# Moving the next block's stack behind the products, and the weights' waits to their first use

## Chip, cores and metric

The kernel runs on one core of a Trainium2 chip. The metric is the device time of one execution in microseconds. The kernel before takes 236.96 us, the median of 3 runs (236.66 to 237.45).

## The reference, cut to what matters

A recommendation tower: rows of 39 embedding tables are looked up for 512 samples, two layers multiply every field with every other field, and a small network stands at the end.

```python
e = stack([tbl_f[ids[:, f]] for f in range(39)], axis=1)     # 512 x 39 x 16
x0 = h = e
for W in (W0, W1):                                           # 128 outputs each
    h = einsum('bfd,bqd,hfq->bhd', x0, h, W.reshape(128, 39, -1))
    outs.append(h)
z = sum(concatenate(outs, axis=1), axis=2)                   # 512 x 256
h = maximum(concatenate([z, dense_ctx], axis=1) @ W_top1 + b_top1, 0)
h = maximum(h @ W_top2 + b_top2, 0)
y = h @ W_top3
```

## The kernel before

The 512 samples go in 16 blocks of 32 samples (512 columns: 32 samples by 16 dimensions), and 4 blocks make a chunk of 128 samples for the part behind them. Each engine has its own program, written out by hand in order, with semaphores between them. Nothing is scheduled: what stands behind a wait in an engine's program waits too. `early_step(0)` handles block 0, `step(n)` block n for 1 to 15, and `last_step` the end. Below, "step n" is `step(n)`.

A block n passes these stations:

- GpSimd gathers its embedding rows by 8 indirect DMAs into `emb` (L324). Seven small tables are looked up in another way: VectorE compares ids with row numbers (`one_hot_columns`, L359), and TensorE multiplies these columns with the tables (`look_up`, L794). The table `MADE` sets which columns are made in which step (5 in steps 1 and 2, 4 in step 3, before that 4 in step 0), and `LOOKED_UP` when TensorE uses them.
- Each value is split into three bf16 parts. ScalarE takes the first (`take_first`), VectorE the rest (`take_rest`, L396), ScalarE the second part of it (`take_second`), VectorE the third (`take_third`, L401). VectorE then turns the parts into `stack`, fields on partitions (`stack_parts`, L415). There are two stacks.
- TensorE spreads the fields over the partitions, by multiplying the stack with 0/1 matrices: one middle operand (`place_middle`, L807, into `turn_ps`) and three outer ones (`place_outer`, L829, into `outer_ps`; call 0 makes two of them, call 1 the third). ScalarE copies what is needed of them to `kept` (`keep_middle`, `keep_outer`).
- VectorE multiplies operands in two halves (`multiply`, L432 and L434), ScalarE rounds the products (`take_hi`, into `products_hi`), VectorE takes what is left (`take_lo`, L444, `products_lo`). TensorE multiplies both with the layer's weights (`layer_hi`, L840, L845 and L846; `layer_lo`, L852). Squares go their own way (L451, L859).
- The layer's result is turned by TensorE (`turn`, L868), copied by ScalarE (`h1t`), and multiplied with a spread of the embedding rows (`diag`) to give the sums over the dimensions (`sum_over_d`, L877), in two phases. Between them stand layer half 1, lookups and parts of the second layer. That part of block n stands in step n + 1.
- For each chunk, the second layer (`z2`, L902) and the top network (`top1`, `top2`, `top3`) are spread over the next chunk's steps: pieces of `z2` in steps 5 to 7, 9 to 11 and 13 to 15, the top in steps 8 and 12.

TensorE's order around the change, in step n: outer operand of call 1 of block n, a piece of z2, turn of n - 1, outer operands of call 0 of block n + 1, layer half 0 of n, middle operand of n + 1, sums of n - 1 phase 0, layer half 1 of n, sums of phase 1. In step 1 alone call 0 already stands behind layer half 0. VectorE's order in step n: products of half 1 of n, low parts of half 1, products of half 0 of n + 1, squares, low parts of half 0, rest, third part and stack of n + 2, one-hot columns. In step 1 the stack of block 2 is made in addition, behind the products.

Ahead of step 1 TensorE waits for the second layer's weights w1 (2496 KB, `w_sb`) and the top network's; ScalarE waits for the top network's.

Of the kernel before, what the change touches and what calls it, by code (L numbers as in the profile page):

```python
# [62 lines left out]
DMAS_IN = 16  # L63
# [20 lines left out]
def dlrm_cin_tower(nc, hot_tiles, table, id_first, id_rest, hot_table, hot_ids, hot_bounds, hot_iota,  # L84
                   select, place, ident, masks, w0_ab, w0_ba, w1, wtop1, wtop1_dense, b1, wtop2, b2, wtop3, dense, out):
    with ExitStack() as ctx:
# [249 lines left out]
        def _(dve):  # L336
# [153 lines left out]
            def step(n, k, more=2):  # L490

                first = n == EARLY
                multiply(n, k, 1, False)
                if first:
                    take_rest(n + 1, k + 1, False)
                if first:
                    take_third(n + 1, k + 1)
                    stack_parts(n + 1, k + 1, False)
                take_lo(n, 1, False)
                if more:  # L500
                    multiply(n + 1, k + 1, 0, False)
                split_squares(n)
                if more:
                    take_lo(n + 1, 0, False)
                if more > 1:
                    take_rest(n + 2, k + 2, False)
                if more and n + 1 >= SPREAD_BY_ACT:
                    spread_rows(n + 1, k + 1)
                if more > 1:
                    take_third(n + 2, k + 2)  # L510
                    stack_parts(n + 2, k + 2, False)
                for c, u in MADE.get(n, ()):
                    one_hot_columns(c, u)

# [33 lines left out]
        def _(act):  # L548
# [13 lines left out]
            def take_second(n, k):  # L562
                act.wait_ge(rest_ready, n + 1)
                copy(part(k, 1), rest[:]).then_inc(second_part, 1)
# [107 lines left out]
            def step(n, k, half, sums_c, c, more=2):  # L672


                mlp = c is not None and k % CHUNK_BLOCKS == 0
                use = (n + 2) // CHUNK_BLOCKS
                first = n == EARLY
                if first:
                    take_first(n + 1, k + 1, 0, False)
                else:  # L680
                    keep_outer(n, k, 1, False)
                square(n, k, False)
                take_h1t(n - 1)
                if first:
                    take_second(n + 1, k + 1)
                take_hi(n, 1, False)
                if mlp:
                    keep_top1(c, 0)
                if more:
                    keep_outer(n + 1, k + 1, 0, False)  # L690
                    keep_middle(n + 1, k + 1, False)
                keep_sums(n - 1, k - 1, sums_c, [0])
                square_hi(n, k, False)
                keep_sums(n - 1, k - 1, sums_c, [1])
                if mlp:
                    keep_top1(c, 1)
                if more:
                    take_hi(n + 1, 0, False, [0])
                if n in TAKEN_OUT:
                    keep_hot(TAKEN_OUT[n])  # L700
                keep_sums(n - 1, k - 1, sums_c, [2])
                if more:
                    take_hi(n + 1, 0, False, [1])
                if more > 1:
                    take_first(n + 2, k + 2, use, False)
                if mlp:
                    keep_top2(c)
                if c is not None and k % CHUNK_BLOCKS == 3:
                    keep_z2(c)
                keep_sums(n - 1, k - 1, sums_c, [3])  # L710
                if more > 1:
                    take_second(n + 2, k + 2)
                if more and n + 1 < SPREAD_BY_ACT:
                    spread_rows(n + 1, k + 1)
                keep_h1(n, False)
                if mlp:
                    keep_y(c)
# [33 lines left out]
            spread_rows(0, 0)  # L751
            for n in range(EARLY):
                early_step(n)
            act.wait_ge(top_loaded, 5 * DMAS_IN)
            for n in range(EARLY, BLOCKS):
                c = (n - 1) // CHUNK_BLOCKS
                step(n, n, (n + 1) // 2, c, c - 1 if c else None, BLOCKS - 1 - n)
                if n == DENSE_STEP:
                    act.wait_ge(dense_loaded, 2 * DMAS_IN)
                    copy(wtop1_dense_hl[:], wtop1_dense_sb[:]).then_inc(dense_rounded, 1)  # L760
                    copy(dense_hl[:], dense_sb[:]).then_inc(dense_rounded, 1)
# [24 lines left out]
        def _(pe):  # L786
# [108 lines left out]
            def z2(c, fields):  # L895

                if fields[0] == 0:
                    pe.wait_ge(sums_ready, SUMS * CHUNK_BLOCKS * (c + 1))
                    pe.wait_ge(top_free, c + 1)
                    pe.wait_ge(hot_ready, CHUNKS)  # L900
                for f in fields:
                    last = nc.tensor.matmul(top_ps[:, 0:CHUNK], w1_sb[:, f, :], sums[:, c % 2, f, :],  # L902
                                            start=(f == 0), stop=(f == FIELDS - 1))
                if fields[-1] == FIELDS - 1:
                    last.then_inc(z2_done, 1)

            def top1(c, half):
                if half == 0:
                    pe.wait_ge(z2_ready, c + 1)
                else:  # L910
                    pe.wait_ge(top1_ready, M1 * c + len(TOP1_HALVES[0]))
                for m in TOP1_HALVES[half]:
                    cols = slice(m * P, (m + 1) * P)
                    u = top_ps[:, m * CHUNK:(m + 1) * CHUNK]
                    nc.tensor.matmul(u, wtop1_sb[:, 0, cols], sums[:, c % 2, FIELDS, :],  # L915
                                     start=True, stop=False)
                    nc.tensor.matmul(u, wtop1_dense_hl[:, cols],
                                     dense_hl[:, c * CHUNK:(c + 1) * CHUNK],
                                     start=False, stop=False)
                    last = nc.tensor.matmul(u, wtop1_sb[:, 1, cols], z2_sb[:],  # L920
                                            start=False, stop=True)
                last.then_inc(top1_done, 1)
# [40 lines left out]
            def step(n, k, half, c, last=False):  # L963

                phase = k % CHUNK_BLOCKS
                mlp = c is not None and phase == 0
                if mlp and c == 0:
                    pe.wait_ge(dense_split, 2)

                def some_z2(i):  # L970

                    if c is not None and phase:
                        first = (phase - 1) * Z2_CUTS[-1]
                        z2(c, range(first + Z2_CUTS[i], first + Z2_CUTS[i + 1]))

                first = n == EARLY
                if first:
                    layer_hi(n, 0, False)
                else:
                    place_outer(n, k, 1, False)  # L980
                if mlp:
                    top1(c, 0)
                some_z2(0)
                turn(n - 1, n + 1)
                if not last and not first:
                    place_outer(n + 1, k + 1, 0, False)
                if not first:
                    layer_hi(n, 0, False)
                layer_lo(n, 0)
                if first:  # L990
                    place_outer(n + 1, k + 1, 0, False)
                if not last:
                    place_middle(n + 1, k + 1, False)

                def between(phase):
                    if phase == 0:
                        layer_hi(n, 1, False)
                        if mlp:
                            top1(c, 1)
                        layer_lo(n, 1)  # L1000
                        for c_, u in LOOKED_UP.get(n, ()):
                            look_up(c_, u)
                        some_z2(1)
                    else:
                        if not last:
                            place_rows(n + 1, k + 1)
                        if mlp:
                            for m in range(M2):
                                top2(c, m)
                        some_z2(2)  # L1010

                sum_over_d(n - 1, k - 1, between)
                layer_squares(n)
                if n <= CHUNK_BLOCKS:

                    pe.wait_ge(product_ready, 4 * (n + 1))
                    keep_warm(5, outer_ps[:, 2, :])
                if mlp:
                    top3(c)
# [63 lines left out]
            pe.wait_ge(ident_loaded, DMAS_IN)  # L1083
            for n in range(EARLY):
                early_step(n)
            pe.wait_ge(w1_loaded, DMAS_IN)
            pe.wait_ge(top_loaded, 5 * DMAS_IN)
            for n in range(EARLY, BLOCKS):
                c = (n - 1) // CHUNK_BLOCKS
                step(n, n, (n - 1) // 2, c - 1 if c else None, n == BLOCKS - 1)  # L1090
# [154 lines left out]
```

## Time and profile before

| | |
|---|---|
| median of 3 runs | 236.96 us (236.66 to 237.45) |
| the profiled execution | 237.91 us, its span 236.1 us |
| TensorE busy | 206.6 us (88%), 1488 matmuls |
| VectorE busy | 173.3 us (73%) |
| ScalarE busy | 155.4 us (66%) |
| GpSimd busy | 139.9 us (59%) |

The profile was taken in one execution; the times of its rows count from the span's start. PE is TensorE's matmuls, PEld its weight loads, which overlap them; DVE is VectorE, ACT ScalarE, POOL GpSimd. A busy share says how much of the time an engine worked, not what it was waiting for: for that one reads the idle time in square brackets behind a row, and what ended it.

### The profile page before, as it was taken

The numbers are of one execution on the slowest core, as the hardware profiler recorded it, in microseconds if no ns is written. First come the engines' busy times: TensorE is split into PE (matmuls) and PEld (weight loads), VectorE is DVE, ScalarE is ACT, GpSimd is POOL, SyncE is SP. The second block draws the span as 40 slices with busy tenths as digits, with TensorE's granted clock in tenths as the row PEclk, the third lists the DMA queues.
The fourth block names the chain that finished last, engine by engine and source line by source line (L and its number), as shares of the span: only waits on it lengthen the run. The fifth ranks groups of instructions, "written<-read, shape, count | busy, mean of one in ns | idle before, by whom it ended". The sixth has DMA issues, their size and how long they took to land.

```text
span 236.1 us, 4153 instructions
## 1 busy us (share of the span) xinstructions
PE 206.6 (88%) x1488; PEld 152.7 (65%) x1488; DVE 173.3 (73%) x250; ACT 155.4 (66%) x327; POOL 139.9 (59%) x132
## 2 busy tenths in 40 slices
PE   0753894898988899999899899999998999999996
PEld 0231551555554577878677678787877787878995
DVE  4497996378989889898998778989878789731000
ACT  2514746486868778797887877878787868736103
POOL 3777778777777777777787777777776000000000
PEclk9975897699999999999999999999999999999999
DMA  4751695100000100010000010100000000000000
GB/s 121 155 202 14 177 386 154 11 11 13 4 10 7 12 8 9 6 16 6 9 8 10 6 12 6 12 7 10 7 8 7 0 0 3 0 0 4 0 3 0
DMA packets 9305, 8.47 MB, mean 36 GB/s; under 512 B 5507, under 2 KB 8195, under 8 KB 9156
## 3 DMA queue, kind: packets, MB, share of 16 engines
q1 hardware_dynamic: 4760, 6.64, 9.1%
q0 software_dynamic: 4096, 1.06, 4.9%
q10 hardware_dynamic: 428, 0.50, 0.8%
q8 instruction: 12, 0.20, 0.3%
q14 instruction: 9, 0.07, 0.1%
HBM read 7.85 MB, written 0.01 MB: 33 GB/s over the span
## 4 chain that ended last, share of the span: by engine, by line
PE 57%; DVE 5%; ACT 4%; issue 3%; DVEq 0%; ACTq 0%
PE top_ps L902 9%; PE sums_ps L877 7%; PE h_ps L845 7%; PE h_ps L852 6%; PE h_ps L846 6%; PE h_ps L1049 4%; PE outer_ps L829 3%; PE top_ps L928 2%; PE turn_ps L868 2%; PE top_ps L915 1%; PE top_ps L920 1%; ACT products_hi L550 1%; PE turn_ps L807 1%; DVE stack L415 1%; PE h_ps L840 1%
## 5 line engine op out<-in xcount | busy, mean ns | idle before, releaser
L324 POOL DMA_INDIRECT emb<-table,rows_sb x128 | 139.7, 1091 | 42.0 <-issue 38.7
L444 DVE TENSOR_TENSOR products_lo<-products,products_hi 128x1024 fp32r<-128x1024 f32 (+1 forms) x54 | 53.2, 1006 | 19.5 <-ACT products_hi L550 16.6
L550 ACT ACTIVATE products_hi<-products 128x1024 fp32r<-128x1024 f32 (+1 forms) x54 | 46.5, 880 | 14.7 <-issue 9.3
L845 PE MATMUL h_ps<-products_hi,w_hi 128*128 128x512 f32 x86 | 41.9, 487 | 0.0
L432 DVE TENSOR_TENSOR products<-outer_ps,kept 128x1024 f32<-128x1024 f32 x32 | 38.8, 1211 | 2.6 <-ACT kept L550 1.9
L550 ACT ACTIVATE sums<-sums_ps 128x320 f32<-128x320 f32 x61 | 26.6, 437 | 12.3 <-PE sums_ps L877 11.3
L846 PE MATMUL h_ps<-products_hi,w_lo 128*128 128x512 f32 x86 | 34.3, 399 | 0.0
L902 PE MATMUL top_ps<-sums,w_sb 128*128 128x128 f32 x234 | 31.4, 279 | 0.5 <-issue 0.5
L902 PEld LDWEIGHTS top_ps<-sums,w_sb 128*128 128x128 f32 x234 | 29.4, 192 | 2.4 <-issue 1.2
L852 PE MATMUL h_ps<-products_lo,w_hi 128*128 128x512 f32 x86 | 26.0, 405 | 0.0
L877 PE MATMUL sums_ps<-diag,h1t 64*128 64x160 f32 x248 | 25.2, 322 | 0.0
L845 PEld LDWEIGHTS h_ps<-products_hi,w_hi 128*128 128x128 f32 x86 | 16.5, 192 | 8.2 <-issue 3.9
L877 PEld LDWEIGHTS sums_ps<-diag,h1t 64*128 64x128 f32 x248 | 17.8, 186 | 6.1 <-issue 4.8
L550 ACT ACTIVATE kept<-outer_ps 128x512 f32<-128x512 f32 x32 | 18.8, 589 | 2.3 <-DVE products L432 1.3
L846 PEld LDWEIGHTS h_ps<-products_hi,w_lo 128*128 128x128 f32 x86 | 16.5, 192 | 5.3 <-issue 2.7
L359 DVE TENSOR_TENSOR one_hot<-hot_all,hot_rows_of_tile 128x1024 bf16<-128x1024 int16 (+1 forms) x28 | 18.0, 705 | 1.1 <-DMA hot_all<-rows_dram 1.1
L852 PEld LDWEIGHTS h_ps<-products_lo,w_hi 128*128 128x128 f32 x86 | 16.1, 192 | 3.8 <-issue 0.2
L829 PE MATMUL outer_ps<-stack,select_sb 128*128 128x512 bf16 x48 | 16.1, 398 | 2.0 <-DVE stack L415 1.1
L840 PE MATMUL h_ps<-products,sums 128*128 128x512 f32 x20 | 11.8, 671 | 4.2 <-DMA w_sb<-w 3.5
L868 PE MATMUL turn_ps<-ident_sb,h_sb 128*128 128x128 f32 x64 | 10.2, 284 | 4.3 <-ACT h_sb L550 4.3
L944 PE MATMUL sums_ps<-select_sb 128*128 128x512 bf16 x22 | 7.5, 504 | 7.1 <-DMA masks_sb<-masks 7.1
L550 ACT ACTIVATE h1t<-turn_ps 128x512 f32<-128x512 f32 x16 | 9.6, 602 | 5.3 <-PE turn_ps L868 5.3
(109 smaller groups left out, 285.9 us busy)
## 6 DMA issues: line engine op xcount, KB each, us to landing
w_sb<-w SPq DMA_DIRECT2D x1, 2496.0 KB, 12.0
emb<-table,rows_sb POOLq DMA_INDIRECT x128
wtop_sb<-wtop SPq DMA_DIRECT2D x2, 512.0 KB
parts<-hot_sb SPq DMA_DIRECT2D x45, 7.0 KB, 1.8
hot_all<-rows_dram SPq DMA_DIRECT2D x1, 672.0 KB
sums<-hot_table ACTq DMA_DIRECT2D x1, 464.0 KB, 3.9
sums<-w_ab SPq DMA_DIRECT2D x1, 448.0 KB, 5.3
sums<-w_ba SPq DMA_DIRECT2D x1, 448.0 KB, 6.3
```

Source lines behind the costliest of these rows:

```text
L324: nc.gpsimd.indirect_dma_start(emb[k][:, j, :], None, table, bass.IndirectOffsetOnAxis(ap=rows_sb[:, n, j:j + 1], axis=0),).then_inc(gathe ...
L359: nc.vector.tensor_tensor(one_hot[t % RING][:, 0:tiles, :], samples.broadcast_to([P, tiles, CHUNK]), hot_rows_of_tile[:, 0:tiles, :], ALU. ...
L432: nc.vector.tensor_tensor(products[h][:, PIECES[0], :], second.broadcast_to([P, 2, COLS]), others[:, 0:2, :], ALU.mult).then_inc(product_r ...
L444: nc.vector.tensor_tensor(products_lo[h][:, tiles, :], products[h][:, tiles, :], products_hi[h][:, tiles, :].bitcast(F32), ALU.subtract).t ...
L550: return nc.scalar.activation(out_, in_, ACT.Copy)
L829: last = nc.tensor.matmul(outer_ps[:, a, :], select_sb[:, 1 + a, :], s, start=True, stop=True)
L845: nc.tensor.matmul(h1_ps[:], w0_hi[:, w, :], hi, start=(w == 0 and not exact), stop=False)
L846: nc.tensor.matmul(h1_ps[:], w0_lo[:, w, :], hi, start=False, stop=False)
L852: last = nc.tensor.matmul(h1_ps[:], w0_hi[:, PER_HALF * h + t, :], products_lo[h][:, t, :], start=False, stop=False)
L868: last = nc.tensor.transpose(turn_ps[:, g * H:(g + 1) * H], cols, ident_sb[:])
L877: last = nc.tensor.matmul(out_[r][:, g * PER_TILE * SLOTS:(g + 1) * PER_TILE * SLOTS], h1t[rows, 2 * phase + g, :], diag[k % 2][rows, :, c ...
L902: last = nc.tensor.matmul(top_ps[:, 0:CHUNK], w1_sb[:, f, :], sums[:, c % 2, f, :], start=(f == 0), stop=(f == FIELDS - 1))
```

## The change

Four edits in the order of instructions and waits; no operation is added or removed.

- VectorE: the stack of block n + 2, made at the end of step n, is made in step n + 1, between the products of half 1 and their low parts.
- TensorE: the two outer operands of call 0 of block n + 1 move from before layer half 0 of block n to behind it, directly before the middle operand, in all steps as in step 1.
- ScalarE, step 1 alone: the second part of block 2 is taken ahead of `h1t` of block 0.
- The waits for w1 and the top network's weights, ahead of step 1, move to their first use: to `z2` of chunk 0 (step 5) and `top1` of chunk 0 (step 8) on TensorE, and to step 6 on ScalarE.

```diff
@@ VectorE, step(n, k, more)
                 multiply(n, k, 1, False)
                 if first:
                     take_rest(n + 1, k + 1, False)
-                if first:
                     take_third(n + 1, k + 1)
+                if more:
                     stack_parts(n + 1, k + 1, False)
                 take_lo(n, 1, False)
...
                 if more > 1:
                     take_third(n + 2, k + 2)
-                    stack_parts(n + 2, k + 2, False)
                 for c, u in MADE.get(n, ()):
                     one_hot_columns(c, u)
@@ ScalarE, step
                 square(n, k, False)
-                take_h1t(n - 1)
                 if first:
                     take_second(n + 1, k + 1)
+                take_h1t(n - 1)
                 take_hi(n, 1, False)
@@ ScalarE, ahead of the steps
-            act.wait_ge(top_loaded, 5 * DMAS_IN)
             for n in range(EARLY, BLOCKS):
+                if n == DENSE_STEP:
+                    act.wait_ge(top_loaded, 5 * DMAS_IN)
@@ TensorE, z2 and top1
                 if fields[0] == 0:
+                    if c == 0:
+                        pe.wait_ge(w1_loaded, DMAS_IN)
...
                 if half == 0:
+                    if c == 0:
+                        pe.wait_ge(top_loaded, 5 * DMAS_IN)
@@ TensorE, step
                 turn(n - 1, n + 1)
-                if not last and not first:
-                    place_outer(n + 1, k + 1, 0, False)
                 if not first:
                     layer_hi(n, 0, False)
                 layer_lo(n, 0)
-                if first:
+                if not last:
                     place_outer(n + 1, k + 1, 0, False)
-                if not last:
                     place_middle(n + 1, k + 1, False)
@@ TensorE, ahead of the steps
-            pe.wait_ge(w1_loaded, DMAS_IN)
-            pe.wait_ge(top_loaded, 5 * DMAS_IN)
```

VectorE, from the third part of block 3 in step 1 to the low parts of half 1 in step 2, before:

```order
L401 TENSOR_TENSOR parts<-rest,parts 128x128
L415 STREAM_TRANSPOSE stack<-parts 128x8x32
L359 TENSOR_TENSOR one_hot<-hot_all,hot_rows_of_tile 128x1024 x5
L432 TENSOR_TENSOR products<-outer_ps,kept 128x1024
L434 TENSOR_TENSOR products<-outer_ps,kept 128x512
L444 TENSOR_TENSOR products_lo<-products,products_hi 128x1024
```

And now:

```order
L401 TENSOR_TENSOR parts<-rest,parts 128x128
L359 TENSOR_TENSOR one_hot<-hot_all,hot_rows_of_tile 128x1024 x5
L432 TENSOR_TENSOR products<-outer_ps,kept 128x1024
L434 TENSOR_TENSOR products<-outer_ps,kept 128x512
L415 STREAM_TRANSPOSE stack<-parts 128x8x32
L444 TENSOR_TENSOR products_lo<-products,products_hi 128x1024
```

The stack of block 3 moved past five one-hot columns and both products.

TensorE in step 3, from the turn of block 2 to the sums of phase 0, before (L829 the outer operands of block 4, L807 its middle one):

```order
L868 MATMUL turn_ps<-ident_sb,h_sb 128x128 x4
L829 MATMUL outer_ps<-stack,select_sb 128x512 x2
L840 MATMUL h_ps<-products,sums 128x512
L845 MATMUL h_ps<-products_hi,w_hi 128x512
L846 MATMUL h_ps<-products_hi,w_lo 128x512
L845 MATMUL h_ps<-products_hi,w_hi 128x512
L846 MATMUL h_ps<-products_hi,w_lo 128x512
L852 MATMUL h_ps<-products_lo,w_hi 128x512 x2
L807 MATMUL turn_ps<-stack,select_sb 128x512
L877 MATMUL sums_ps<-diag,h1t 128x160 x4
```

And now:

```order
L868 MATMUL turn_ps<-ident_sb,h_sb 128x128 x4
L840 MATMUL h_ps<-products,sums 128x512
L845 MATMUL h_ps<-products_hi,w_hi 128x512
L846 MATMUL h_ps<-products_hi,w_lo 128x512
L845 MATMUL h_ps<-products_hi,w_hi 128x512
L846 MATMUL h_ps<-products_hi,w_lo 128x512
L852 MATMUL h_ps<-products_lo,w_hi 128x512 x2
L829 MATMUL outer_ps<-stack,select_sb 128x512 x2
L807 MATMUL turn_ps<-stack,select_sb 128x512
L877 MATMUL sums_ps<-diag,h1t 128x160 x4
```

The outer operands moved behind the seven matmuls of layer half 0.

## Rows read from the trace of the kernel before

**Rows 1.** The page's part 4: the chain that ended last, by engine.
```profile
PE 57%; DVE 5%; ACT 4%; issue 3%; DVEq 0%; ACTq 0%
```

**Rows 2.** Timeline, step 10: start, duration, engine, operation, [idle before <-releaser].
```profile
147.03 0.59 ACT L550 ACTIVATE kept<-outer_ps 128x512 f32<-128x512 f32 x1
...
148.01 0.11 PEld L829 LDWEIGHTS outer_ps<-stack,select_sb 128*128 128x128 bf16 x2 [0.21 <-DVE stack L415]
...
150.54 0.10 PEld L807 LDWEIGHTS turn_ps<-stack,select_sb 128*128 128x128 bf16 x1 [0.28 <-issue]
```

**Rows 3.** Timeline, step 1.
```profile
39.54 2.07 PE L840 MATMUL h_ps<-products,sums 128*128 128x512 f32 x2 [3.48 <-DMA w_sb<-w]
...
40.75 0.31 ACT L550 ACTIVATE parts<-emb 128x128 bf16<-128x128 f32 x1 [2.24 <-DMA emb<-table,rows_sb]
...
44.21 0.60 ACT L550 ACTIVATE h1t<-turn_ps 128x512 f32<-128x512 f32 x1 [2.63 <-PE turn_ps L868]
...
45.36 0.67 DVE L415 STREAM_TRANSPOSE stack<-parts 128x256 f32<-128x256 f32 x1
...
46.09 0.61 PE L829 MATMUL outer_ps<-stack,select_sb 128*128 128x512 bf16 x2 [1.07 <-DVE stack L415]
...
46.53 0.38 PE L807 MATMUL turn_ps<-stack,select_sb 128*128 128x512 bf16 x1
...
47.90 1.22 DVE L432 TENSOR_TENSOR products<-outer_ps,kept 128x1024 f32<-128x1024 f32 x1 [0.65 <-ACT kept L550]
...
49.05 0.68 DVE L434 TENSOR_TENSOR products<-kept 128x512 f32<-128x512 f32 x1
...
49.64 0.75 DVE L451 SCALAR_TENSOR_TENSOR squares_hl<-squares_hl,masks_sb,squares 128x512 fp32r<-128x512 f32 x1
...
51.20 0.30 ACT L550 ACTIVATE parts<-emb 128x128 bf16<-128x128 f32 x1
```

**Rows 4.** Block 3's last gather; DMA share of 46:52, 40 slices; the page's clock, 40 slices.
```profile
46.48 1.60 POOL L324 DMA_INDIRECT emb<-table,rows_sb  x1 [0.30 <-issue]
...
DMA  0000034011101100022200000025000000031000
...
PEclk9975897699999999999999999999999999999999
```

**Rows 5.** Timeline, step 2.
```profile
56.36 1.21 DVE L432 TENSOR_TENSOR products<-outer_ps,kept 128x1024 f32<-128x1024 f32 x1
...
57.36 0.10 PEld L807 LDWEIGHTS turn_ps<-stack,select_sb 128*128 128x128 bf16 x1 [0.28 <-issue]
...
61.91 0.81 PE L877 MATMUL sums_ps<-diag,h1t 64*128 64x160 f32 x8
...
63.09 0.30 ACT L550 ACTIVATE parts<-emb 128x128 bf16<-128x128 f32 x1
...
63.53 0.29 DVE L396 TENSOR_TENSOR rest<-emb,parts 128x128 f32<-128x128 f32 x1
```

**Rows 6.** Timeline, step 3.
```profile
68.24 1.21 DVE L432 TENSOR_TENSOR products<-outer_ps,kept 128x1024 f32<-128x1024 f32 x1
...
69.11 0.10 PEld L807 LDWEIGHTS turn_ps<-stack,select_sb 128*128 128x128 bf16 x1 [0.28 <-issue]
...
73.09 0.81 PE L877 MATMUL sums_ps<-diag,h1t 64*128 64x160 f32 x8
...
75.41 0.28 DVE L396 TENSOR_TENSOR rest<-emb,parts 128x128 f32<-128x128 f32 x1
```

**Rows 7.** Timeline, step 4.
```profile
79.46 1.21 DVE L432 TENSOR_TENSOR products<-outer_ps,kept 128x1024 f32<-128x1024 f32 x1
...
80.97 0.10 PEld L807 LDWEIGHTS turn_ps<-stack,select_sb 128*128 128x128 bf16 x1 [0.28 <-issue]
```

**Rows 8.** Timeline, step 7.
```profile
113.40 1.22 DVE L432 TENSOR_TENSOR products<-outer_ps,kept 128x1024 f32<-128x1024 f32 x1
...
115.29 0.10 PEld L807 LDWEIGHTS turn_ps<-stack,select_sb 128*128 128x128 bf16 x1 [0.28 <-issue]
```

## The prediction

> **What bounds the kernel now.** I read the page's chain first: TensorE holds 57% of the span in the chain that ended last, VectorE 5% and ScalarE 4% [rows 1]. So what matters is where TensorE stands still, and who holds it. I then read the timeline step by step (a step handles one block of 32 samples; steps 1 to 15).
>
> In a late step TensorE works without a break. The only wait in front of it is 0.21 us of its weight load, for VectorE's transpose of the next block's stack [rows 2]. Two lines matter there: `kept` at 147.03 (ScalarE releases the second half of the products) and the middle operand, L807, at 150.54.
>
> Step 1 looks different. TensorE waits 3.48 us until 39.54 for the load of w1, ScalarE 2.24 us until 40.75 for the gathered rows of block 2, then 2.63 us more until 44.21, before `h1t`, for TensorE's turn. The second part of block 2 stands behind `h1t` in ScalarE's queue, so stack 2 is made only at 45.36 [rows 3].
>
> Steps 2 to 4 take 11.8 and 11.9 us from one L807 to the next (57.36, 69.11, 80.97) [rows 5 to 7], since VectorE also builds the one-hot columns there.
>
> **Edit 1: waits for weights moved to the first use, and block 2's second part taken ahead of h1t (step 1).** TensorE's layer of block 1 starts at about 36.1 (39.54 - 3.48). Layer half 0 and the turn took from 39.54 to 44.2 at the low clock (below), some 2.4 us at the high one; with the low parts and a short wait TensorE is through at about 39.3, an estimate. ScalarE's first part of block 2 still starts at 40.75, since only its gather lets it go. Behind it stand three operations of 0.3 us each and two hand-overs: rest 41.1 to 41.4, second to 41.8, third to 42.1. Stack 2 starts at 42.1 in place of 45.36, which is 3.2 us earlier, and what follows could be 3.2 us earlier too. But at the end of the step ScalarE takes the first part of block 3, at 51.20 [rows 3]. Its last gather is issued at 46.48 and lasts 1.60, so 48.08; the DMA row of 46 to 52 us, in slices of 0.15 us, shows these packets in slices 18 to 21, up to 49.2, and nothing more of them [rows 4]. With the landing I take 49.4. The gain is capped at 51.20 - 49.4 = 1.8 us.
>
> It can be less, because of the clock. The page's PEclk row shows 0.7 and 0.6 in slices 7 and 8 (35 to 47 us) [rows 4]: after the w1 wait of 3.5 us TensorE was granted its low level, 1.2 GHz. In the new order it waits from 39.3 for stack 2 until 42.8, again 3.5 us. If the level falls there, the work that now is on the path (46.09 to 51.20 in rows 3, 5.1 us at 2.4 GHz) runs in part at half rate. The low stretch before covers about 7 us of the two slices; if it lasts from 42 to 49, the 6 us from 42.9 on do the work of 3, and first-part 3 starts at about 50.9: gain 0.3. The whole stretch low gives 42.9 + 2 x 5.1 = 53.1, a loss of 1.9. I take 1.1, midway between 1.8 and 0.3, and keep 1.8 and -1.9 as ends.
>
> The Trainium skill (TensorE: Matmul & The Clock Gate, section "HAM oscillation — how this bites in real kernels") says that a wait put between bursts of matmuls lets the gate halve the clock, and that the burst behind it pays. The trace agrees, with the 0.7 and 0.6 just named. By that rule the gain of this edit would be 0.3, without it 1.8 (rival E).
>
> **Edit 2: the next stack behind the products (VectorE).** Before, in the order: third part, stack, one-hot columns, products of half 1, low parts. After: third part, one-hot columns, products, stack, low parts. The products start one stack earlier, about 0.6 us (0.67 less overlap), and the stack ends 1.15 + 0.59 + 0.67 = 2.41 us behind the products' start (47.90 to 49.05 to 49.64, and the stack of rows 3).
>
> **Edit 3: both outer operands moved behind layer half 0, beside the middle one (TensorE).** They cost 0.44 us (46.09 to 46.53), wherever they stand. But TensorE now stops there until the stack is made, 0.06 us behind its end, and everything queued behind it (middle operand, sums of the block before, layer half 1, lookups, sums of phase 1) waits too. So L807 starts at the products' start + 2.41 + 0.06 + 0.44 = + 2.91 us, if TensorE is there by then.
>
> *Steps 2 to 4* (shifts against the trace before, without the gain of edit 1):
> Step 2: products start 56.36 - 0.6 = 55.76, L807 at 58.67 in place of 57.36 [rows 5]: +1.3. TensorE would be there at 57.36 - 0.44 = 56.9, so it is the stack that decides. The sums of phase 1 ended at 61.91 + 0.81 = 62.72; now 64.03. ScalarE's first part 4 ended 0.67 later (63.09 + 0.30) and VectorE's rest follows: 64.7 in place of 63.53: +1.2.
> Step 3: products 68.24 + 1.2 - 0.6 = 68.84, L807 at 71.75 in place of 69.11: +2.6. Sums of phase 1 end at 73.09 + 0.81 + 2.6 = 76.5, rest 0.7 later at 77.2 in place of 75.41 [rows 6]: +1.8. Before, VectorE's own chain set that rest; now the loop through TensorE is the longer one.
> Step 4: products 79.46 + 1.8 - 0.6 = 80.66, L807 at 83.57 in place of 80.97 [rows 7]: +2.6.
> From step 5 there are no one-hot columns, and what has been lost is carried on: +2.6 us. The low parts' wait for ScalarE's high parts does go (the stack fills it), but in its place the next products wait: from the stack's end to them go 1.87 us (46.03 to 47.90 in rows 3), more than the low parts take.
>
> *Late steps.* `kept` at 147.03 with the duration 0.59 lets the products start at 147.62. Stack ready at 150.03, TensorE's outer operands at 150.09, L807 at 150.53, against 150.54 [rows 2]. TensorE would arrive at 150.54 - 0.44 - up to 0.2 = 149.9 to 150.1. So one wait for the stack is replaced by another of the same size: nothing, for nine steps. Ends: 0.15 us a step won if the stack is that much earlier, 0.1 lost if later: -1.4 to +0.9 in all.
>
> *Step 7.* Behind step 6 both engines split the dense inputs, and VectorE's products start only at 113.40, L807 at 115.29 [rows 8]. The stack in front of them goes, but ScalarE's copies hold the splitting, so they win 0.3 us of the 0.6: 113.1 + 2.91 = 116.0, +0.7 (ends 0.4 and 1.0).
>
> **Sum.** -1.1 (step 1) + 2.6 (steps 2 to 4) + 0.7 (step 7) + 0 (late steps) = +2.2 us. The profiled execution took 237.91 us (span 236.1): 240.1. The median of the runs is 236.96, 0.95 lower, and I predict on it: 239.1 us.
>
> **The rivals.**
> A, the stack is late for TensorE (above): 239.1; own range 238.0 to 240.6.
> B, faster: VectorE is the bound of steps 2 to 4. For it: it idles only some tenths a step there, the stack fills its wait of about 0.6 us for high parts, so it would save 3 x 0.6 = 1.8, and with the full 1.8 of step 1 the time is 233.4; with half of that 235.2. It decides if TensorE reaches L807 later than stack + 0.5, that is, if its slack at 57.36, 69.11 and 80.97 is above 1.3 us. Against: at 61.91 to 63.53 sums, first part and rest follow each other with no slack [rows 5].
> C, the late steps gain what the wait in rows 2 shows: 0.14 x 9 = 1.3 less than A, and the full 1.8 of step 1, 0.7 less: 237.1, no change. For: the wait stands in each late step. Against: the stack, ready at 148.0 before, is made 2 us later, as late as TensorE's new place.
> D, the low clock covers the whole new path of step 1, or each late step loses 0.1: 241 to 242. For: the fall before. Against: it was over after some 7 us.
> E, the clock falls during the wait for stack 2 and comes back after some 7 us, as it did before: step 1 gains 0.3 in place of 1.1, all else as in A: 239.9. For: a wait of the same length. Against: where in the wait the fall came may differ. The Trainium skill's page named above states this as the rule, and the trace before agrees, with its 0.7 and 0.6.
>
> **How the numbers follow.** A 0.40, E 0.26, B 0.14, C 0.12, D 0.08. A measurement of this kernel tells a change from 0.3% on, 0.7 us: 236.25 to 237.67. A gives slower, E and D too, C mostly same, B faster: slower 0.74, same 0.13, faster 0.13. The range 236.8 to 240.7 holds A and E, and C's upper part; B and D are left out.
>
> **What would show it.** In the profile after: TensorE at L840 near 36 us; stack 2 near 42.1 and first part 3 at 49.4 or later; L829 with a wait of about 1.3 us for the stack in steps 2, 3 and 4, and L807 of step 4 near 82.5 (80.97 + 2.6 - 1.1); the late steps as far apart as before; L829 with over 1 us of wait near 115. The forecast is wrong if L829 has no wait in steps 2 to 4, or if the late steps come 0.1 us or more closer together.

## The result

The changed kernel takes 240.29 us (median of 4 runs, 238.42 to 240.37), the kernel before 237.09 (4 runs, 236.66 to 237.45). The ratio is 1.012, with a 95% interval of 1.007 to 1.017: slower by 1.2%. Forecast were 239.1 us and a range of 236.8 to 240.7. At 237.09 us the ratio is 2.8 us (1.5 to 4.0). The profiled execution took 240.31 us with a span of 238.5, 2.4 us above the span before. Executions more than 1.5% above the fastest of their kernel are slow ones and are left out of the ratios here and below: one of the kernel before, two of the six of the last kernel in the table.

From the page of the changed kernel: clock in 40 slices, the chain by engine, and the group of the outer operands (busy, mean ns, idle before and its releaser).

```profile
PEclk9975999599999999999999999999999999999999
...
PE 45%; issue 8%; DVE 7%; ACT 7%; DVEq 0%; ACTq 0%
...
L829 PE MATMUL outer_ps<-stack,select_sb 128*128 128x512 bf16 x36 | 12.1, 411 | 14.9 <-DVE stack L415 14.3
```

TensorE's share of the chain fell from 57% [rows 1] to 45%. The outer operands have 14.3 us of TensorE's idle time before them, in 7 waits for the stack, where the page before has 1.1 us in this place. Not all of it is new: 5.5 us of it are waits in the head, ahead of step 1, 4.1 are in step 1, and 4.8 are in steps 2, 3, 4 and 7. Records of matmuls are missing here (36 of 48 show), and where the first of two is missing, the wait in front of the second is printed too long. In the PEclk row slices 7 and 8 were low in step 1 before (0.7 and 0.6) [rows 4]; now it is slice 8 alone (0.5, 41.7 to 47.7 us).

The timeline of step 1 after, which answers to [rows 3]:

```profile
35.30 1.10 PE L840 MATMUL h_ps<-products,sums 128*128 128x512 f32 x2
...
40.10 0.31 ACT L549 ACTIVATE parts<-emb 128x128 bf16<-128x128 f32 x1 [2.44 <-DMA emb<-table,rows_sb]
...
41.04 0.57 ACT L549 ACTIVATE h1t<-turn_ps 128x512 f32<-128x512 f32 x1
...
41.49 0.66 DVE L415 STREAM_TRANSPOSE stack<-parts 128x256 f32<-128x256 f32 x1
...
42.20 0.13 PEld L829 LDWEIGHTS outer_ps<-stack,select_sb 128*128 128x128 bf16 x2 [4.08 <-DVE stack L415]
...
42.61 0.63 PE L829 MATMUL outer_ps<-stack,select_sb 128*128 128x512 bf16 x1 [4.05 <-DVE stack L415]
43.04 0.64 PE L807 MATMUL turn_ps<-stack,select_sb 128*128 128x512 bf16 x1
...
49.91 0.44 ACT L549 ACTIVATE sums<-sums_ps 128x320 f32<-128x320 f32 x1 [2.61 <-PE sums_ps L877]
50.24 0.30 ACT L549 ACTIVATE parts<-emb 128x128 bf16<-128x128 f32 x1
```

The wait for w1 is gone, `h1t` has no wait, and stack 2 starts at 41.49 in place of 45.36. TensorE waits for it until 42.2, where the load of the first outer operand stands (that matmul has no record), so some 3.6 us and not 4.05. But block 3's first part starts only 1.0 us earlier (50.24 against 51.20): ScalarE now waits 2.61 us for TensorE's sums, and TensorE's matmuls of 512 columns (L829, L807) last 0.63 and 0.64 us, where L807 took 0.38 [rows 3]. That is the low clock. Before, the same copy of the sums waited 0.29 us:

```profile
50.86 0.44 ACT L550 ACTIVATE sums<-sums_ps 128x320 f32<-128x320 f32 x1 [0.29 <-PE sums_ps L877]
```

Steps 2 to 4 after, which answer to [rows 5, 6, 7]:

```profile
54.51 1.21 DVE L432 TENSOR_TENSOR products<-outer_ps,kept 128x1024 f32<-128x1024 f32 x1
...
56.24 0.65 DVE L415 STREAM_TRANSPOSE stack<-parts 128x256 f32<-128x256 f32 x1
...
56.95 0.11 PEld L829 LDWEIGHTS outer_ps<-stack,select_sb 128*128 128x128 bf16 x2 [1.59 <-DVE stack L415]
...
57.17 0.38 PE L829 MATMUL outer_ps<-stack,select_sb 128*128 128x512 bf16 x1 [1.39 <-DVE stack L415]
57.39 0.38 PE L807 MATMUL turn_ps<-stack,select_sb 128*128 128x512 bf16 x1
...
62.76 0.44 ACT L549 ACTIVATE sums<-sums_ps 128x320 f32<-128x320 f32 x1 [1.62 <-PE sums_ps L877]
...
63.42 0.29 DVE L396 TENSOR_TENSOR rest<-emb,parts 128x128 f32<-128x128 f32 x1 [0.97 <-ACT parts L549]
...
69.89 0.60 PE L829 MATMUL outer_ps<-stack,select_sb 128*128 128x512 bf16 x2 [1.25 <-DVE stack L415]
...
70.33 0.38 PE L807 MATMUL turn_ps<-stack,select_sb 128*128 128x512 bf16 x1
...
75.81 0.29 DVE L396 TENSOR_TENSOR rest<-emb,parts 128x128 f32<-128x128 f32 x1 [0.42 <-ACT parts L549]
...
81.73 0.61 PE L829 MATMUL outer_ps<-stack,select_sb 128*128 128x512 bf16 x2 [0.71 <-DVE stack L415]
```

These rows show the whole loop: products, stack, TensorE's wait, its sums late, ScalarE waiting for the sums, and VectorE waiting 0.97 and 0.42 us for ScalarE, where its rest had no wait before [rows 5, 6]. TensorE's waits for the stack are about 1.2 us in step 2 (the 1.39 counts from the second of two matmuls, whose first has no record), 1.25 in step 3 and 0.71 in step 4.

### The profile page after: what moved, and what is told of

Read it like the earlier page. It is cut to its first block, busy times and chain, and to the rows that moved or that the text cites. A ratio compares the mean times of both kernels' runs of the same rounds, so it can differ in the third digit from the quotient of the medians.

```text
span 238.5 us, 4137 instructions
## 1 busy us (share of the span) xinstructions
PE 204.6 (86%) x1471; PEld 151.2 (63%) x1488; DVE 174.2 (73%) x250; ACT 155.8 (65%) x327; POOL 136.1 (57%) x132
## 4 chain that ended last, share of the span: by engine, by line
PE 45%; issue 8%; DVE 7%; ACT 7%; DVEq 0%; ACTq 0%
PE sums_ps L877 8%; PE top_ps L904 6%; PE h_ps L845 5%; PE h_ps L846 4%; PE h_ps L852 4%; PE h_ps L1050 4%; PE outer_ps L829 3%; DVE products L434 2%; DVE stack L415 2%; PE top_ps L932 2%; ACT h_sb L549 2%; ACT products_hi L549 2%; ACT kept L549 1%; PE turn_ps L807 1%; PE top_ps L919 1%
## 5 line engine op out<-in xcount | busy, mean ns | idle before, releaser
L324 POOL DMA_INDIRECT emb<-table,rows_sb x128 | 135.9, 1062 | 42.1 <-issue 38.4
L845 PE MATMUL h_ps<-products_hi,w_hi 128*128 128x512 f32 x86 | 40.8, 475 | 0.0
L877 PE MATMUL sums_ps<-diag,h1t 64*128 64x160 f32 x248 | 25.9, 328 | 0.0
L829 PE MATMUL outer_ps<-stack,select_sb 128*128 128x512 bf16 x36 | 12.1, 411 | 14.9 <-DVE stack L415 14.3
L829 PEld LDWEIGHTS outer_ps<-stack,select_sb 128*128 128x128 bf16 x48 | 3.7, 100 | 17.4 <-DVE stack L415 14.0
L451 DVE SCALAR_TENSOR_TENSOR squares_hl<-squares_hl,masks_sb,squares 128x512 fp32r<-128x512 f32 x16 | 12.0, 749 | 0.4 <-ACT squares_hl L597 0.4
```

The costliest lines, as they stand in the source:

```text
L324: nc.gpsimd.indirect_dma_start(emb[k][:, j, :], None, table, bass.IndirectOffsetOnAxis(ap=rows_sb[:, n, j:j + 1], axis=0),).then_inc(gathe ...
L451: nc.vector.scalar_tensor_tensor(squares_hl[:], squares_hl[:].bitcast(F32), masks_sb[:, PER_TILE:PER_TILE + 1], squares[:], ALU.mult, ALU. ...
L829: last = nc.tensor.matmul(outer_ps[:, a, :], select_sb[:, 1 + a, :], s, start=True, stop=True)
L845: nc.tensor.matmul(h1_ps[:], w0_hi[:, w, :], hi, start=(w == 0 and not exact), stop=False)
L877: last = nc.tensor.matmul(out_[r][:, g * PER_TILE * SLOTS:(g + 1) * PER_TILE * SLOTS], h1t[rows, 2 * phase + g, :], diag[k % 2][rows, :, c ...
```

## The experiments

All eight are measured against the kernel before, and each ratio is one of runs on the same chip. The first four (edits 1, 3, 2 and 3, 2 alone) ran on one chip, the last four on another. A span is that of one execution; the microseconds behind a ratio are the ratio at 237.09 us.

| kernel | ratio to before | 95% interval | span of its profile |
|---|---|---|---|
| changed kernel (edits 1, 2, 3) | 1.012 | 1.007 to 1.017 | 238.5 |
| edit 1 alone | 0.9945 | 0.991 to 0.998 | 235.0 |
| edit 3 alone | 0.9926 | 0.989 to 0.996 | 234.9 |
| edits 2 and 3 | 1.012 | 1.008 to 1.016 | 240.1 |
| edit 2 alone | 1.165 | 1.158 to 1.173 | 275.5 |
| edits 1 and 3 | 0.991 | 0.9875 to 0.994 | 232.9 |
| changed, stacks 3 to 5 early | 1.000 | 0.997 to 1.003 | 235.6 |
| changed, with 12 extra matmuls | 1.006 | 1.004 to 1.009 | 237.2 |
| edits 1 and 3, with 12 extra matmuls | 0.988 | 0.981 to 0.995 | 234.0 |

The table below has the start of TensorE's matmul of the middle operand (L807, or the line that answers to it) in six timelines. The distance of neighbours shows where time goes. The column names the block; block n's operand is made in step n - 1.

| block | before | edit 1 | edit 3 | edits 2, 3 | changed | edits 1, 3 |
|---|---|---|---|---|---|---|
| 3 | 57.37 | 56.27 | 57.50 | 59.14 | 57.39 | 55.41 |
| 4 | 69.11 | 68.00 | 69.22 | 72.08 | 70.33 | 67.14 |
| 5 | 80.97 | 79.87 | 81.10 | 83.92 | 82.18 | 79.00 |
| 7 | 103.76 | 102.66 | 103.50 | 106.74 | 105.08 | 101.43 |
| 8 | 115.30 | 114.19 | 114.13 | 118.94 | 117.30 | 112.06 |
| 11 | 150.55 | 149.44 | 149.82 | 154.33 | 152.72 | 147.79 |
| 12 | 161.32 | 160.20 | 160.45 | 165.19 | 163.57 | 158.42 |
| 15 | 196.49 | 195.37 | 195.28 | 200.54 | 198.90 | 193.25 |

### Edit 1 alone

```diff
@@ ScalarE, step
-                take_h1t(n - 1)
                 if first:
                     take_second(n + 1, k + 1)
+                take_h1t(n - 1)
@@ TensorE and ScalarE: the waits for w1 and the top weights at their first use
```

Expected: 

> Edit 1 alone: the waits for the weights at their first use, and block 2's second part ahead of h1t in step 1; stack and outer operands where they were before. Theory (the stack behind one-hot columns and products is what costs): this part is a gain, 1.1 us against before, between 0.3 (TensorE's clock falls in the wait for stack 2) and 1.8 (the landing of block 3's rows caps it). Rival (the moved waits themselves delay something, for example the clock): slower than before by 0.5 us or more.

Measured: 0.9945, at 237.09 us that is 1.3 us faster (0.5 to 2.1). So this part is a gain, and the rival falls. In its step 1 TensorE waits for stack 2 as in the changed kernel:

```profile
42.42 1.03 PE L830 MATMUL outer_ps<-stack,select_sb 128*128 128x512 bf16 x2 [3.67 <-DVE stack L415]
...
50.36 0.30 ACT L550 ACTIVATE parts<-emb 128x128 bf16<-128x128 f32 x1
```

Block 3's middle operand comes 1.10 us earlier than before (56.27 against 57.37), and that distance stays to the end (1.12 at block 15). But 0.70 us of it are there already at block 1 (31.18 against 31.88), ahead of every edit, so this timeline shows 0.4 us that the edit can have brought.

### Edit 3 alone

```diff
                 turn(n - 1, n + 1)
-                if not last and not first:
-                    place_outer(n + 1, k + 1, 0, False)
                 if not first:
                     layer_hi(n, 0, False)
                 layer_lo(n, 0)
-                if first:
-                    place_outer(n + 1, k + 1, 0, False)
                 if not last:
+                    place_outer(n + 1, k + 1, 0, False)
                     place_middle(n + 1, k + 1, False)
```

Expected: 

> Edit 3 alone: the two outer operands behind layer half 0, with the stack still made early, at the end of the step before. Theory: no loss in steps 2 to 4 and 7, since the stack is ready long before TensorE comes; the wait of 0.21 us of the late steps goes, 0.1 to 0.15 us a step over nine steps: 0.8 to 1.4 us faster, L807 14 in place of 13 late steps closer together. Rival (ScalarE's copy of the outer operand is what counts, and it now comes 0.3 us later): no change or up to 1 us slower.

Measured: 0.9926, 1.8 us faster (0.9 to 2.6). Its late step, which answers to [rows 2]:

```profile
146.48 0.59 ACT L550 ACTIVATE kept<-outer_ps 128x512 f32<-128x512 f32 x1
...
146.72 0.69 DVE L415 STREAM_TRANSPOSE stack<-parts 128x256 f32<-128x256 f32 x1
...
149.38 0.12 PEld L829 LDWEIGHTS outer_ps<-stack,select_sb 128*128 128x128 bf16 x2 [0.27 <-issue]
...
149.82 0.38 PE L807 MATMUL turn_ps<-stack,select_sb 128*128 128x512 bf16 x1
```

The stack is ready at 147.4 and TensorE comes at 149.4, so it waits for nobody. The late steps are 10.63 us apart (blocks 11 and 12: 149.82 and 160.45), against 10.77 before. Step 7 wins too, which was not expected: block 8 is made 10.63 us behind block 7, against 11.54, of which 0.6 us is given back in step 8. ScalarE's copy of the outer operand, which the rival had as the cost, starts 0.21 us behind the middle operand's matmul (150.03 against 149.82), where both started at 150.55 before; the steps are shorter all the same.

### Edits 2 and 3

```diff
@@ VectorE, step(n)
+                if more:
                     stack_parts(n + 1, k + 1, False)
                 take_lo(n, 1, False)
...
-                    stack_parts(n + 2, k + 2, False)
@@ TensorE, step: as in edit 3 alone
```

Expected: 

> Edits 2 and 3 without edit 1: stack behind the products, outer operands behind layer half 0, waits for the weights as before. Theory: 2.6 (steps 2 to 4) + 0.7 (step 7) + about 0.1 us per late step = 3.3 to 4.2 us slower than before; it is slower than the changed kernel by what edit 1 gives, about 1.1. Rival (the changed kernel is slower because of edit 1): about as fast as before.

Measured: 1.012, 2.8 us slower (1.8 to 3.7), where 3.3 to 4.2 were forecast, so the forecast was rather high. The span is 4.0 us longer, but its execution was the slowest of the six (241.94 us, their median 240.46). The rival that edit 1 is to blame falls. Whether edit 1 gains 1.1 us here too the ratios don't tell (1.012 for both); the spans differ by 1.6 us. Against edit 3 alone the moved stack costs 1.9%, 4.5 us, and 5.2 us of span.

### Edit 2 alone

```diff
@@ VectorE, step(n): as in edits 2 and 3; TensorE as before
```

Expected: 

> Edit 2 alone: the stack behind the products, the outer operands still ahead of layer half 0. Theory: TensorE then waits for the stack before each layer half 0. In a late step the stack is ready about 2.1 us behind the turn's end, so each of the 9 late steps costs about 2 us and steps 2 to 4 and 7 more: 20 to 30 us slower. It shows that edit 3 hides most of what edit 2 costs. Rival (TensorE has slack of a microsecond or more in each step): under 10 us slower.

Measured: 1.165 in two runs, 39 us slower, above the forecast 20 to 30. Together with edit 3 the moved stack costs some 5 us, so edit 3 does hide most of it. From its waits (total, times, longest), its timeline in a late step, and its page:

```profile
PE outer_ps L829 <- DVE stack L415: 30.6, 14, 3.5
...
178.56 0.61 PE L829 MATMUL outer_ps<-stack,select_sb 128*128 128x512 bf16 x2 [2.06 <-DVE stack L415]
...
PEclk9955997959689599999688899999989999999999
```

A late step costs 2.1 us more, as expected: blocks 11 and 12 are 12.86 us apart in place of 10.77. The excess is in steps 2 to 4 and 7, where blocks 3, 4, 5 and 8 follow their neighbours 5.5, 5.4, 4.6 and 4.9 us later than before, 20 us in place of the 2 to 12 that the expectation left for them. The clock row shows why in part: in these four steps, and in 8 and 12, TensorE was granted the low level.

### The changed kernel, with stacks 3 to 5 early

```diff
@@ VectorE, step(n)
-                if more:
+                if more and n - 1 not in (1, 2, 3):
                     stack_parts(n + 1, k + 1, False)
...
                     take_third(n + 2, k + 2)
+                    if n in (1, 2, 3):
+                        stack_parts(n + 2, k + 2, False)
```

Expected: 

> The changed kernel with the stacks of blocks 3, 4 and 5 made early again, at the end of steps 1 to 3, ahead of the one-hot columns; from block 6 on behind the products. Theory (the stack behind the one-hot columns costs 2.6 us by the forecast): 2.2 to 2.8 us less than the changed kernel, so a ratio to before of about 1.000 to 1.003; steps 2 to 4 as far apart as before (11.74, 11.86, 12.0), step 7 still 12.2 in place of 11.5, late steps still 10.85. Rival (the loss is spread over all steps): at most 1 us less than the changed kernel.

Measured: 1.000, 1.2% below the changed kernel, 2.8 us by the ratios (1.4 to 4.2, an estimate from the two intervals), and 2.9 by the spans (235.6 against 238.5). Three stacks in front of the one-hot columns give back all that the changed kernel lost against before. Blocks 4 to 6 are 11.74, 11.88 and 11.99 us apart, as before; block 8 still comes 12.21 us behind block 7, and late blocks 10.84 (block 13 behind block 12). The rival of an evenly spread loss falls. These stacks were moved in front of the one-hot columns and of the products at once, so how much each of the two costs in steps 2 to 4 was not separated.

### The changed kernel, with TensorE kept at work in step 1

```diff
                 layer_lo(n, 0)
+                if first:
+                    keep_warm(12, sums_ps[:, 0, :])
                 if not last:
```

Expected: 

> The changed kernel with twelve more matmuls of 512 columns into a bank not in use, in step 1 between the low parts of half 0 and the outer operands, so that TensorE works on in its wait for stack 2 (about 2.6 of 4.1 us). Theory (the low clock of 41.6 to 48.5 us costs edit 1 most of its gain): the clock stays at 2.4 GHz there, the step's end comes about 1 to 1.5 us earlier, and the whole kernel 1 us. Rival (the landing of block 3's rows, not the clock, holds step 1): under 0.3 us.

Measured: 1.006, 0.5% below the changed kernel, which is 1.3 us by ratio and by span. The two intervals overlap (1.004 to 1.009, 1.007 to 1.017), so the gain is likely and not certain. The stretch of 38 to 50 us (busy and count for PE, PEld, DVE, ACT and POOL; then granted clock, DMA share, GB/s), TensorE's start on the layer of block 1, stack 2, and ScalarE's first part of block 3:

```profile
38.00:50.00 12.00, 11.70 (x62) 6.20 (x60) 9.33 (x12) 9.21 (x22) 9.26 (x10) 1.00 0.12 16
...
37.57 1.10 PE L840 MATMUL h_ps<-products,sums 128*128 128x512 f32 x2
...
41.91 0.68 DVE L415 STREAM_TRANSPOSE stack<-parts 128x256 f32<-128x256 f32 x1
...
49.00 0.31 ACT L549 ACTIVATE parts<-emb 128x128 bf16<-128x128 f32 x1 [0.53 <-DMA emb<-table,rows_sb]
```

The same stretch of the changed kernel:

```profile
38.00:50.00 12.00, 7.95 (x34) 4.56 (x34) 6.96 (x10) 5.86 (x12) 9.43 (x9) 0.72 0.11 15
```

With work in the wait the clock stays at 2.4 GHz (1.00), without it the mean is 0.72. And now the second limit shows: the first part of block 3 waits 0.53 us for its gathered rows. From the start of stack 2 to that first part it takes 7.09 us here and 8.75 in the changed kernel, in absolute times 1.2 us less (50.24 to 49.00). This is no clean price of the clock: in this execution TensorE came to the layer of block 1 at 37.57, 2.3 us later than in the changed kernel (35.30), so its wait for stack 2 would have been shorter without the twelve matmuls too. And the two of the twelve runs in which the clock never fell (mean 1.00) took 238.75 and 238.53 us, little less than their median of 238.81.

### Edits 1 and 3, without and with the extra matmuls

```diff
@@ TensorE, step: as in edit 3 alone; ScalarE, z2, top1: as in edit 1 alone
@@ the second kernel only: keep_warm(12, sums_ps[:, 0, :]) behind layer_lo(n, 0) in step 1
```

Expected for the first: 

> Edits 1 and 3 together, without the moved stack. Theory (each gain stands by itself, the stack alone costs): the two ratios multiply, 0.9945 x 0.9926 = 0.987, about 3 us faster than before; late steps 10.63 us from L807 to L807. Rival (edit 1's gain is noise or is eaten by the clock): as edit 3 alone, 0.993.

Measured: 0.991, 2.2 us faster than before (1.4 to 3.0); its span is 3.2 us shorter. The product 0.987 lies just outside the interval, edit 3 alone (0.9926) within it; each factor is itself uncertain by 0.003 to 0.004. So by the ratios the two gains may add up, or edit 1 may bring little here. The timelines don't settle it: block 15 is 3.24 us earlier than before, of which 0.83 are there at block 1, so 2.41; counted in the same way it is 0.42 with edit 1 (1.12 less 0.70) and 1.08 with edit 3 (1.21 less 0.13), together 1.50.

Against this kernel the changed one differs by the moved stack alone, and both executions are equally far at block 1 (the load of its middle operand starts at 31.05 and 31.03). At block 2, before the moved stack can act, the changed kernel is 0.64 us later (43.04 against 42.40), at block 15 5.65 (198.90 against 193.25). So the moved stack costs 5.0 us by the timelines, and 2.1% or 5.0 us by the ratios.

Expected for the second: 

> Edits 1 and 3 with the twelve matmuls in step 1 and the stack made early. Theory: another 1 us faster than edits 1 and 3 alone, some 4 us faster than before (ratio 0.983). Rival (rows of block 3 hold the step, or extra matmuls delay the outer operands): no difference to edits 1 and 3.

Measured: 0.988 (0.981 to 0.995), not told apart from the first. Its clock row and its first part of block 3:

```profile
PEclk9975899997999999999999999999999999999999
...
49.26 0.31 ACT L550 ACTIVATE parts<-emb 128x128 bf16<-128x128 f32 x1 [1.19 <-DMA emb<-table,rows_sb]
```

The low slice moved from step 1 into step 2, and ScalarE waits 1.19 us for the rows. The expected microsecond isn't there. These two have the lowest ratios of all; from edit 3 alone (0.989 to 0.996) neither is told apart.

## Why the prediction was right

The direction and the place hold, and the size nearly: +2.2 us forecast, +2.4 between the profiled executions, 2.8 by the ratio and 3.2 between the medians. The part on steps 2 to 4 and 7 was right as a mechanism; the hit in step 1 is in part luck, and the term of the late steps was sized too small. By its steps, against edit 1 alone, so that the same step 1 stands in both (at block 2 the changed kernel's execution is 0.20 us ahead, 43.04 against 43.24):

- Step 1: gain 1.1 us forecast, which was the middle between 1.8 (the clock holds) and 0.3 (it falls in the wait for stack 2, rival E). The clock fell: it was low from 41.7 to 48.5 us, in the changed kernel and with edit 1 alone. That is E's case, and E's time, 239.9 us, is nearer to the measured 240.29 than 239.1. E had the first part of block 3 at 50.9. It came at 50.24 and 50.36, since block 2's rows let ScalarE go at 40.10 in place of 40.75 and stack 2 came 0.6 us earlier than forecast (41.49 against 42.1). But these executions were ahead by 0.85 and 0.70 us at block 1 already, where no edit acts. Counted from there, the first part of block 3 gained 0.1 us in both, 0.8 in edits 1 and 3, and 1.5 in the kernel with stacks 3 to 5 early, where the low stretch lasted 3.4 us in place of 6.8. So the gain of step 1 differs from execution to execution, and that 1.1 came out between blocks is in part luck. The ratio of edit 1 alone says 1.3 us (0.5 to 2.1); edits 2 and 3 with and without edit 1 have the same ratio.
- Steps 2 to 4: +2.6 forecast. The shifts of blocks 3, 4 and 5 were to be +1.3, +2.6, +2.6 and are +1.12, +2.33 and +2.31 (57.39 - 56.27, 70.33 - 68.00, 82.18 - 79.87); with the 0.20 of block 2 they are 1.32, 2.53 and 2.51. The third of these steps costs nothing more, as in the working. TensorE's wait there is only 0.71 us, where about 1.3 was expected. Step 3 makes 4 columns and not 5, which would fit, but was not tested.
- Step 7: +0.7 forecast. The shift grows from 2.42 (block 7) to 3.11 (block 8): +0.69. Its rows, which answer to [rows 8]:

```profile
114.40 1.23 DVE L432 TENSOR_TENSOR products<-outer_ps,kept 128x1024 f32<-128x1024 f32 x1
...
116.86 0.61 PE L829 MATMUL outer_ps<-stack,select_sb 128*128 128x512 bf16 x2 [1.43 <-DVE stack L415]
...
117.30 0.38 PE L807 MATMUL turn_ps<-stack,select_sb 128*128 128x512 bf16 x1
```

- Late steps: nothing forecast, +0.4 in all measured (3.11 at block 8, 3.53 at block 15), with steps 10.85 us apart in place of 10.77. This term was sized too small, though within its ends (-1.4 to +0.9). A late step after, which answers to [rows 2]:

```profile
159.96 0.59 ACT L549 ACTIVATE kept<-outer_ps 128x512 f32<-128x512 f32 x1
...
160.58 1.23 DVE L432 TENSOR_TENSOR products<-outer_ps,kept 128x1024 f32<-128x1024 f32 x1 [0.42 <-ACT kept L549]
...
161.72 0.68 DVE L434 TENSOR_TENSOR products<-outer_ps,kept 128x512 f32<-128x512 f32 x1
...
162.32 0.75 DVE L415 STREAM_TRANSPOSE stack<-parts 128x256 f32<-128x256 f32 x1
...
163.12 0.11 PEld L829 LDWEIGHTS outer_ps<-stack,select_sb 128*128 128x128 bf16 x2 [0.49 <-DVE stack L415]
...
163.57 0.38 PE L807 MATMUL turn_ps<-stack,select_sb 128*128 128x512 bf16 x1
```

The chain is the one of the working. Its stack takes 0.75 us, where I had taken the 0.67 of step 1 [rows 3]; the 0.08 is the difference per step. The load stands idle for 0.49 us, where 0.21 stood before [rows 2]; but with edit 3 alone, where nobody is waited for, it stands idle for 0.27, so some 0.22 us are the wait for the stack, as forecast. By as much the late steps are longer than with edit 3 alone (10.85 against 10.63).

The rival with the other sign (B: VectorE bounds steps 2 to 4, and filling its wait pays) is answered by its own test: TensorE's slack was to be above 1.3 us, and the rows show TensorE waiting about 1.2, 1.25 and 0.71 us at just that place. Rival C had a true core: the wait of the late steps could be had, 0.14 us each, but by edit 3 alone. Moving the stack as well put the wait back.

The extra 0.8 us between the medians (3.2) and the spans (2.4) have a likely cause, which is not shown. How long TensorE is at the low clock differs between executions of one kernel, and the time with it: the runs of the kernel before with a mean clock of 0.971 have medians of 236.6 and 236.9 us on the two chips, those with 0.964 of 238.1 and 237.7. Three of the changed kernel's four runs had 0.964 and took 240.3 us, the fourth 0.971 and 238.42. At 0.964 on both sides the difference is 2.2 to 2.6 us. The clocks of the four runs behind the 237.09 are not on record.

## What to carry to other kernels

An operation of 0.7 us that fills a wait on its own engine isn't free: ask when its result is wanted. Here it moved behind one-hot columns and products (in step 2 it starts at 56.24, with edit 1 alone at 51.68), and TensorE, whose program is in fixed order, stood still with everything queued behind the operand. Two moves that belong together by design can have opposite signs: measured apart, the later placing on TensorE won 0.7% and the later making on VectorE lost 1.9%, and a time of both shows only their sum. When a start-up wait goes, look for the next gate in line and for the clock in the new wait, before counting the whole wait as won.

## What the runs showed of the hardware

- The same transpose of 128x256 fp32 takes 0.65 us in some places and 0.75 in others: in the changed kernel 0.65 in steps 2 to 4 and 0.72 to 0.76 in the late steps, from step 1 on 0.66 to 0.69 everywhere in the kernel before and with edit 3 alone. What beside it sets this was not tested.
- In edit 2 alone TensorE waits for the stack in every step, mostly 2 to 3.5 us, and its granted clock fell many times: the mean was 0.907 over the whole run against 0.964 before. It fell at all four waits of 2.89 to 3.52 us (steps 2, 3, 4 and 7) and at two of the seven of 2.06 to 2.12 us (steps 8 and 12). So a part of the 39 us is the matmuls at the low clock, not the waits. The Trainium skill (TensorE: Matmul & The Clock Gate, section "HAM oscillation — how this bites in real kernels") describes a loop in which a wait in each round lets the gate halve the clock, so that the next burst of matmuls starts slow. The 0.907 agrees with it, and so does the 0.72 of step 1 behind its one wait.
- Twelve matmuls put into the wait of step 1 went with a clock that stayed up there (1.00 against 0.72), but in the faster kernel the low stretch then came one step later, with no gain to be seen in four runs.
